# Two-layer cross-attention: bf16 one-hot selection with three bf16 terms, a second PSUM bank for the values, and work in other slots

## The diff under test

- Selection: the one-hots are bf16, and kv1 holds each float32 value as the sum of three bf16 terms (high, middle, low). Each selected 128x128 block is now three bf16 matmuls that add up in PSUM, in place of one float32 matmul.
- The terms: ScalarE copies each projected half twice (bf16 high term, and float32 into the new kvf), GpSimd subtracts, ScalarE writes the middle term, GpSimd subtracts again for the low term.
- Banks: pairs of batches take turns in ps_s (even) and ps_tok (odd) for the values, their transposes and the normalising. Selections of v of odd batches go to ps_tok. The second half of the projection of k and v goes to ps_l, and its matmul from step 4 to step 3.
- Slots: the copies of a projection go from steps 4 and 5 to 3 and 4; the squares of the context from steps 1 and 2 to steps 6 and 7 of the group before; the context load one group earlier; the rsqrt of the context (crs) from step 3 to 1; the copy of layer 0's v stands ahead of the copy of onT.
- y isn't a tile any more: the sum is written into xb.

```diff
@@ -111,11 +111,12 @@
         vpad = [sb(f"vpad{i}", [P, GROUP, H, 32]) for i in range(2)]
-        kv1 = sb("kv1", [P, 4 * GROUP, 2 * P])
+        kv1 = sb("kv1", [P, 4 * GROUP, 3, 2 * P], BF16)
+        kvf = sb("kvf", [P, 2, 2, 2 * P])
         cssq = [sb(f"cssq{i}", [P, GROUP]) for i in range(2)]
...
         crs = [sb(f"crs{i}", [P, GROUP]) for i in range(2)]
-        onehot = [sb(f"onehot{i}", [P, 3, GT]) for i in range(2)]
+        onehot = [sb(f"onehot{i}", [P, 3, GT], BF16) for i in range(2)]
...
@@ -204,7 +204,19 @@
         def kv_bank(g, half):
-            return ps_prep if g else (ps_l, ps_s)[half]
+            if g == 0:
+                return (ps_l, ps_s)[half]
+            return (ps_prep, ps_l)[half]
+
+        def kv_term(g, half, t):
+            at = (GROUP * g + 2 * half) % (4 * GROUP)
+            return kv1[:, at:at + 2, t, :]
+
+        def select_bank(i, which):
+            return (ps_s, ps_tok)[which] if i % 2 else ps_l
+
+        def pair_bank(j):
+            return ps_tok if j % 2 else ps_s
...
@@ -343,8 +355,10 @@
                         max_rows(j)
-                if u == 5 and is_group(G + 2) and G >= -1:
-                    load_cg(G + 2)
+                if n == -8:
+                    load_cg(1)
+                if u == 5 and is_group(G + 3) and G >= -1:
+                    load_cg(G + 3)
                 if u == 6 and is_group(G):
@@ -405,6 +419,15 @@
                         pool.tensor_tensor(k3[:, 2, :], kf[:, :], k3[:, 1, :], ALU.subtract).then_inc(k_lo, 1)
+                if (u == 0 or u == 1) and is_group(G):
+                    g, half = G, u
+                    pool.wait_ge(kvf_ok, 2 * g + half + 1)
+                    pool.tensor_tensor(kvf[:, half, :, :], kvf[:, half, :, :], kv_term(g, half, 0), ALU.subtract).then_inc(kv_r, 1)
+                if (u == 2 or u == 3) and is_group(G):
+                    g, half = G, u - 2
+                    pool.wait_ge(kv_mid, 2 * g + half + 1)
+                    pool.tensor_tensor(kv_term(g, half, 2), kvf[:, half, :, :], kv_term(g, half, 1), ALU.subtract).then_inc(kv_lo, 1)
+
                 if u == 3 or u == 7:
@@ -420,17 +443,17 @@
                         pool.wait_ge(c0_ok, 1)
-                    need(pool, y_ok, g - 1)
+                    need(pool, tn_ok, g - 1)
                     pool.tensor_tensor(xb[g % 2][:, :, :], xres[g % 2][:, :, :],
...
-                if n == -9 or (u == 3 and is_group(G + 1) and G >= 0):
+                if n == -9 or (u == 1 and is_group(G + 1) and G >= 0):
                     g = max(G + 1, 0)
...
                     pool.wait_ge(cms_ok, g + 1)
-                    need(pool, kv1_ok, 2 * (g - 1))
+                    need(pool, kvf_ok, 2 * (g - 1))
                     pool.tensor_tensor(crs[g % 2][:, :], cms[:, :], m_half[:, :], ALU.pow).then_inc(crs_ok, 1)
@@ -540,8 +563,10 @@
                 need(pe, m_ok, j)
-                if j == 0:
-                    pe.wait_ge(kv1_ok, 1)
+                if j % 2 == 0:
+                    need(pe, kvf_ok, min(2 * (j // 2 + 1), 2 * NG))
+                else:
+                    pe.wait_ge(kvf_ok, 1)
                 if j % 2 == 0:
...
@@ -582,7 +607,8 @@
                 elif g:
-                    pe.wait_ge(kv1_ok, 2 * g + 1)
+                    need(pe, m_ok, min(2 * g, NP))
+                    need(pe, prodk_ok, GROUP * (g - 3) + 3)
                 bank = kv_bank(g, half)
@@ -594,19 +620,21 @@
                 pe.wait_ge(exp_ok, 4 * (j + 1))
-                if j == 0:
+                if j % 2 == 0:
+                    pe.wait_ge(kvf_ok, 2)
+                    need(pe, prodk_ok, GROUP * (g - 1))
+                else:
                     pe.wait_ge(c0_ok, 1)
-                if j % 2 == 0:
                     need(pe, y_ok, g)
-                else:
-                    pe.wait_ge(on_ok, j)
+                    need(pe, prodv_ok, GROUP * (g - 1))
+                bank = pair_bank(j)
                 for i in range(2):
...
                                 at = 1024 * c + 512 * e + P * k
-                                last = nc.tensor.matmul(ps_tok[32 * k:32 * k + 32, 2 * P * i + P * c:2 * P * i + P * (c + 1)],
+                                last = nc.tensor.matmul(bank[32 * k:32 * k + 32, 2 * P * i + P * c:2 * P * i + P * (c + 1)],
                                                         vpad[g % 2][:, b % GROUP, 2 * (4 * c + k) + e, :],
...
@@ -629,10 +657,11 @@
                 g, i = b // GROUP, b % GROUP
-                bank = ps_s if i % 2 else ps_l
+                bank = select_bank(i, which)
                 for j in range(3):
-                    last = nc.tensor.matmul(bank[:, P * j:P * (j + 1)], onehot[g % 2][:, j, S * i:S * (i + 1)],
-                                            kv1[:, b % (4 * GROUP), P * which:P * (which + 1)], start=True, stop=True)
+                    for t in range(3):
+                        last = nc.tensor.matmul(bank[:, P * j:P * (j + 1)], onehot[g % 2][:, j, S * i:S * (i + 1)],
+                                                kv1[:, b % (4 * GROUP), t, P * which:P * (which + 1)], start=(t == 0), stop=(t == 2))
                 return last
@@ -640,7 +669,7 @@
                     pe.wait_ge(oh2_ok, g + 1)
-                    pe.wait_ge(kv1_ok, 2 * (g + 1))
+                    pe.wait_ge(kv_lo, 2 * (g + 1))
                     need(pe, m_ok, min(2 * (g + 2) + 2, NP))
@@ -656,7 +685,9 @@
                     need(pe, m_ok, min(2 * (g + 2) + 3, NP))
-                elif i >= 2:
+                elif i == 1:
+                    pe.wait_ge(y_ok, min(g + 2, NG))
+                else:
                     pe.wait_ge(prodv_ok, b - 1)
@@ -679,6 +710,7 @@
                     if is_group(G - 3):
+                        pe.wait_ge(on_ok, min(2 * G - 1, NP))
                         pe.wait_ge(o1_ok, 2 * (G - 2))
@@ -704,14 +736,13 @@
                         project_kv(G + 1, 0)
+                        project_kv(G + 1, 1)
                     if is_group(G - 1):
...
                         values(2 * G)
-                    if is_group(G + 1) and G >= 0:
-                        project_kv(G + 1, 1)
                     if 0 <= 2 * G + 2 < NP:
...
@@ -777,10 +808,16 @@
                 bank = kv_bank(g, half)
+                need(act, kv_lo, 2 * (g - 1) + half + 1)
                 for i in range(2):
-                    last = act.activation(kv1[:, (GROUP * g + 2 * half + i) % (4 * GROUP), :], bank[:, 2 * P * i:2 * P * (i + 1)],
-                                          ACT.Copy, scale=crs[g % 2][:, 2 * half + i:2 * half + i + 1])
-                last.then_inc(kv1_ok, 1)
+                    src, at = bank[:, 2 * P * i:2 * P * (i + 1)], 2 * half + i
+                    act.activation(kv1[:, (GROUP * g + at) % (4 * GROUP), 0, :], src, ACT.Copy, scale=crs[g % 2][:, at:at + 1])
+                    last = act.activation(kvf[:, half, i, :], src, ACT.Copy, scale=crs[g % 2][:, at:at + 1])
+                last.then_inc(kvf_ok, 1)
+
+            def middle_kv(g, half):
+                act.wait_ge(kv_r, 2 * g + half + 1)
+                act.activation(kv_term(g, half, 1), kvf[:, half, :, :], ACT.Copy).then_inc(kv_mid, 1)
...
@@ -832,13 +869,15 @@
                     copy_kv(0, 1)
-                if (u == 4 or u == 5) and is_group(G + 1) and G >= 0:
-                    copy_kv(G + 1, u - 4)
+                if (u == 3 or u == 4) and is_group(G + 1) and G >= 0:
+                    copy_kv(G + 1, u - 3)
+                if u == 1 and is_group(G):
+                    middle_kv(G, 0)
                 if (u == 0 and is_group(G - 1)) or (u == 4 and is_group(G)):
...
                     need(act, tok_ps, j)
-                    act.activation(pvs[:, :, :].rearrange("p a n -> p (a n)"), ps_tok[:, :], ACT.Copy).then_inc(pvs_ok, 1)
+                    act.activation(pvs[:, :, :].rearrange("p a n -> p (a n)"), pair_bank(j)[:, :], ACT.Copy).then_inc(pvs_ok, 1)
                 if u == 0 and is_group(G - 3):
@@ -850,14 +889,16 @@
                         act.activation(mTs[j % 2][:, :], ps_l[0:4 * T, 0:2 * P], ACT.Copy).then_inc(m_ok, 1)
-                if (u == 1 or u == 2) and is_group(G + 1) and G >= 0:
-                    square(G + 1, range(2 * u - 2, 2 * u))
+                if u >= 6 and is_group(G + 2) and G >= -1:
+                    square(G + 2, range(2 * u - 12, 2 * u - 10))
+                if u == 2 and is_group(G + 1) and G >= 0:
+                    copy_v(G + 1)
                 if u == 2 and is_group(G - 1):
...
                     act.activation(onT[:, :], ps_tok[:, :], ACT.Copy).then_inc(onT_ok, 1)
-                if u == 2 and is_group(G + 1) and G >= 0:
-                    copy_v(G + 1)
+                if u == 2 and is_group(G):
+                    middle_kv(G, 1)
                 if u == 5 and is_group(G - 1):
```

(23 more changed lines are left out.)

## What the kernel has to compute

```python
# layer 0
attn = jnp.einsum('bhqd,bhkd->bhqk', qh, kh) / jnp.sqrt(jnp.float32(dk))
attn = jnp.where(mask[:, None, None, :] == 0, jnp.float32(-1000000000.0), attn)
scores = jax.nn.softmax(attn, axis=-1)
out = jnp.einsum('bhqk,bhkd->bhqd', scores, vh)
...
x = out + residual
mu = jnp.mean(x, axis=-1, keepdims=True)
var = jnp.mean(jnp.square(x - mu), axis=-1, keepdims=True)
return (x - mu) / jnp.sqrt(var + 1e-05) * ln_gamma + ln_beta
# layer 1
q = split(rmsnorm(x_tokens, gamma_q) @ Wq.T)
kn = rmsnorm(ctx, gamma_kv)
k = split(kn @ Wk.T)
v = split(kn @ Wv.T)
mask = (jnp.abs(ctx_pos - ctx_index_per_token[:, :, None]) <= 1)[:, None]
scores = jnp.einsum('bhqd,bhkd->bhqk', q, k) / math.sqrt(hd)
w = jnp.square(jax.nn.relu(scores))
w = jnp.where(mask, w, 0.0)
denom = jnp.maximum(w.sum(-1, keepdims=True), EPS_DEN)
out = jnp.einsum('bhqk,bhkd->bhqd', w / denom, v)
return x_tokens + out @ Wo.T
```

## Baseline

| what | value |
|---|---|
| time, median of 3 (range) | 299.24 us (299.21 to 300.67) |
| the profiled execution: its time, its span | 296.93 us, 295.1 us |
| busy in the span: PE, DVE, ACT, POOL | 225.5, 199.2, 154.9, 157.5 us |
| busy from 150 to 180 us (30 us): PE, DVE, ACT, POOL | 26.87, 23.63, 20.03, 17.98 us |
| granted TensorE clock there, in the whole span | 1.00, 0.90 |
| q projection (L559) of two groups in turn starts at | 140.50 and 169.35 us, 28.85 us apart |
| ACT idle ahead of the exponentials (L792), waiting for PE, in the span | 38.2 us |
| DVE idle ahead of the row maxima (L903), waiting for PE, in the span | 33.1 us |

### One profiled run, no edit

One profiled execution on the slowest core, in us unless ns is written; L12 is line 12 of the kernel. 1 busy time (PEld: TensorE's weight loads), 2 busy tenths in 40 slices (PEclk: granted clock), 3 DMA queues, 4 the chain that ended last, 5 costly groups with the idle time before them and its releaser, 6 DMA issues.

```text
span 295.1 us, 7565 instructions
## 1 busy us (share of the span) xinstructions
PE 225.5 (76%) x2978; PEld 178.6 (61%) x2978; DVE 199.2 (68%) x325; ACT 154.9 (52%) x308; POOL 157.5 (53%) x225
## 2 busy tenths in 40 slices
PE   3507389698799789978997899787887978916734
PEld 1106237466578676867786668676776767816633
DVE  7735955546668778777877787777876575764630
ACT  2134258648858577657665756664765456122000
POOL 8991125016383649365936592567337538449140
PEclk9857758869989999999999999999999999978965
DMA  5599235435335352544253424321010300100101
GB/s 145 176 242 203 61 113 165 143 94 152 111 103 170 92 129 58 147 108 129 59 153 102 128 75 109 95 74 34 24 41 2 83 28 2 39 0 1 37 3 36
DMA packets 33003, 27.03 MB, mean 92 GB/s; under 512 B 3158, under 2 KB 30662, under 8 KB 32966
## 3 DMA queue, kind: packets, MB, share of 16 engines
q1 hardware_dynamic: 31094, 24.96, 30.9%
q10 hardware_dynamic: 1872, 1.58, 2.4%
HBM read 11.51 MB, written 2.12 MB: 46 GB/s over the span
## 4 chain that ended last, share of the span: by engine, by line
PE 28%; POOL 23%; DVE 21%; issue 18%; ACT 5%; SPq 2%; DMA 2%; POOLq 1%; DVEq 0%; ACTq 0%
DVE negm L903 8%; PE ps_s L634 4%; PE ps_tok L609 4%; POOL o L470 3%; PE ps_l L634 3%; PE ps_prep L577 3%; POOL x L483 3%; POOL tg L480 3%; DVE prod L937 2%; POOL tg L488 2%; PE ps_b L516 2%; POOL crs L434 2%; PE ps_prep L559 2%; PE ps_a L536 2%; POOL rstd L454 2%
## 5 line engine op out<-in xcount | busy, mean ns | idle before, releaser
L903 DVE TENSOR_REDUCE negm<-ps_a 128x8 f32<-128x1024 f32 x60 | 73.2, 1219 | 33.1 <-PE ps_a L536 33.1
L792 ACT ACTIVATE probs<-ps_b 128x1024 f32<-128x1024 f32 x64 | 65.2, 1019 | 38.4 <-PE ps_b L516 38.2
L609 PE MATMUL ps_tok<-probs,vpad 128*32 128x128 f32 x1024 | 32.3, 280 | 9.8 <-DVE y L1005 9.7
L609 PEld LDWEIGHTS ps_tok<-probs,vpad 128*32 128x32 f32 x1024 | 28.1, 113 | 16.0 <-issue 15.5
L634 PE MATMUL ps_l<-kv,onehot 128*128 128x128 f32 x192 | 29.1, 290 | 6.9 <-DVE prod L937 6.1
L634 PEld LDWEIGHTS ps_l<-kv,onehot 128*128 128x128 f32 x192 | 25.2, 200 | 9.0 <-DVE prod L937 7.4
L634 PE MATMUL ps_s<-kv,onehot 128*128 128x128 f32 x192 | 28.6, 287 | 1.3 <-DVE outg L985 1.3
L516 PE MATMUL ps_b<-qst,kst 64*128 64x128 bf16 x512 | 26.5, 225 | 4.0 <-ACT probs L792 2.1
L536 PE MATMUL ps_a<-kst,qst 62*128 62x128 bf16 x480 | 25.1, 227 | 2.5 <-DVE negm L903 2.5
L634 PEld LDWEIGHTS ps_s<-kv,onehot 128*128 128x128 f32 x192 | 25.3, 201 | 2.2 <-DVE outg L985 2.1
L516 PEld LDWEIGHTS ps_b<-qst,kst 64*128 64x128 bf16 x512 | 15.1, 97 | 14.2 <-issue 6.9
(11 more groups left out here) (118 smaller groups left out, 498.4 us busy)
## 6 DMA issues: line engine op xcount, KB each, us to landing
qst<-q SPq DMA_DIRECT2D x48, 128.0 KB, 2.6
kst<-k SPq DMA_DIRECT2D x36, 128.0 KB
xT<-in_xT_dram SPq DMA_DIRECT2D x8, 256.0 KB, 3.2
cT<-in_ctxT_dram SPq DMA_DIRECT2D x8, 256.0 KB, 3.0
cg<-in_ctx_dram SPq DMA_DIRECT2D x8, 256.0 KB, 4.2
xres<-in_x_dram SPq DMA_DIRECT2D x8, 256.0 KB, 4.4
out_dram<-outg SPq DMA_DIRECT2D x8, 256.0 KB, 2.7
kst<-k ACTq DMA_DIRECT2D x12, 128.0 KB
```

Source lines behind the costliest of these rows:

```text
L609: last = nc.tensor.matmul(ps_tok[32 * k:32 * k + 32, 2 * P * i + P * c:2 * P * i + P * (c + 1)], vpad[g % 2][:, b % GROUP, 2 * (4 * c + k) ...
L792: act.activation(probs[b % 3][:, 1024 * c:1024 * (c + 1)], ps_b[:, :], ACT.Exp, scale=SCALE).then_inc(exp_ok, 1)
L903: nc.vector.tensor_reduce(negm[j % 2][:, b % 2, :, 4 * c:4 * c + 4], max_bank(i)[:, :].rearrange("p (e t k) -> p e t k", e=2, t=4), AX.X, ...
```

## Measured

The kernel now needs 2.6% less time.

| what | before | after |
|---|---|---|
| median time (range) | 299.23 us (293.01 to 300.67, 4 runs) | 286.17 us (285.7 to 287.45, 4 runs) |
| profiled execution: time, span | 296.93, 295.1 us | 285.76, 284.0 us |
| ratio, with its 95% interval | | 0.9741 (0.9691 to 0.9791) |

The kernel became faster. The medians lie 4.4% apart and the ratio says 2.6%: executions of the kernel before range over 7.7 us, the longer ones at a lower granted clock (beside the experiments, 294.13 to 294.91 us at 0.931 to 0.938, 298.67 to 301.57 us at 0.885 to 0.926), and the ratio compares with the shorter ones, against which the gain is about 7.6 us (286.17/0.9741 = 293.8, an estimate). The two profiled executions are 11.2 us apart, and that is the difference explained here; most of what follows goes by the length of one group in the middle of the span, where both have the full clock.

A forecast was written before the change was run, and what follows sets the result against it. TensorE, busy about nine tenths of a 28.85 us group, was taken to bound it. Terms 0.5 + 1.56 - 0.5, about 1.5 us in each of seven groups: 299.2 - 10.7 gives 288.5 us, 8 times in 10 between 282 and 298.

The forecast's parts named there:

- The selection: On TensorE, nine bf16 products take 0.54 us, not 0.67; 1.0 us over eight selections a group, about half exposed: 0.5 us.
- the rival of dearer selections: Weight loads not hidden, a selection takes 1.0 us; group loses 2.6, gains 1.1; about 310 us; slower by over 0.5%: 0.12.
- The product itself: On TensorE, a full 128x128 bf16 product costs what a pair of score products does, 0.06 us.
- The bank: Even pair's values wait 1.56 us a group for y, behind VectorE; in their own bank they don't.
- The added work: ScalarE 2.9 us more a group, its doubled copy taking back about 0.5 us; GpSimd's 4.6 us expected to fit.
- The step from the group to the kernel: About 1.5 us of 28.85 in each of seven full groups, 10.7 us off 299.2 us.
- The start: Start of the run, outside the seven full groups: little gain expected there, as at the end.

## Afterwards

### Why the prediction was right, and where its reasons were not

The prediction was 288.5 us, between 282 and 298, with a chance of 0.81 for faster. Measured: 286.17 us, ratio 0.9741 (0.9691 to 0.9791). It said that a group of four batches would lose 1.5 of 28.85 us; it lost 1.92.

**Main cause.** TensorE, the engine that is busy nine tenths of the time, no longer stands for 1.56 us a group ahead of the values of the even pair of batches, waiting for VectorE's sum y; and its selections became cheaper by more than the work added for them costs. With another bank for these values and the new slots, but the float32 selection, a group took 27.31 us in place of 28.84. The nine bf16 products without the work for their terms brought it to 26.29 us, and that work put back 0.63 us: 26.92 us, the whole change.

The wait goes in either of two ways: the bank takes away what it waits for, and the slots put the projection of the second half (0.86 us on TensorE) into it. So what each part is worth hangs on the order. Bank first: 1.63 us for the bank (the kernel took 288.53 us), -0.10 for the slots, 0.39 for the selection with its added work. Slots first: 0.87 us for the slots (293.24 us), 1.06 for the selection with its added work (287.6 us), and nothing for the bank. No run puts the slots back in the finished kernel.

**The selection: mis-sized.** The prediction gave 0.13 us for each of eight selections, and let only half of the sum count, 0.5 us, without saying why; for the rival of dearer selections it counted the whole sum. A selection went from 0.67 to 0.51 us, 0.16 us or 1.3 us a group, and two kernels that differ in it alone (bank and slots new, no work for the terms) are 1.02 us a group apart, 27.31 and 26.29. This is the term that failed: four fifths of what was taken off TensorE came back, and not half of a smaller sum. The product itself was sized well, 0.06 us expected and 0.057 measured (0.51/9). The rival, by which weight loads of full bf16 products aren't hidden and a selection takes 1.0 us, fell.

**The bank: sized right, but not needed in the finished kernel.** The prediction booked 1.56 us, the wait of the values for y, and alone on the kernel before the bank takes 1.63 us off a group, to 27.21 us. Undone in the kernel after, it costs nothing: 26.91 us a group. The prediction did not price the projection moved from behind the values to ahead of them, which fills 0.86 us of the same wait. What is left of the wait, 0.69 us, is hidden, because the transposition behind the values can't start before ScalarE's doubled copy of the projected half has ended: it starts 0.26 us behind that end with the bank undone, and 0.25 us behind it in the kernel after. With the work for the terms left out the bank is worth 0.61 us again (26.90 against 26.29).

**The added work: right.** Predicted were 0.5 us a group for ScalarE's doubled copy ahead of the transposition, and nothing for GpSimd's 4.6 us. The trace shows TensorE waiting 0.67 us there. Without the second copy, the middle and low terms and the subtractions a group took 26.29 us, 0.63 us less. GpSimd, busy for 25.13 of 30 us, adds nothing to that; no run took its passes away alone.

**The sum.** Predicted were 0.5 for the selection, 1.56 for the wait and -0.5 for the added work; measured are 1.02, 1.53 (28.84 to 27.31, bank and slots together) and -0.63, which make 1.92. That the slots were left out of the sum did no harm, because they buy the same wait as the bank; the prediction did not see that, and here it was lucky. The difference to the forecast (1.56, told as about 1.5) is 0.52 us more for the selection, less 0.13 us for the added work and 0.03 us at the wait.

The step from the group to the kernel was rough. The 10.7 us taken off are neither seven times 1.5 (10.5) nor seven times 1.56 (10.9). The trace has four groups that gained 1.92 each, 7.7 us, and not seven; two ahead of them gained 3.8 us, partly at a higher granted clock (0.94 from 60 to 90 us, 0.89 before). The start, said to give little, took 2.2 us, and the end gave 1.8 us. And the prediction started from 299.2 us: by the medians it forecast 3.6% less where 4.4% came, and by the ratio, 2.6% came. So the closeness of 288.5 to 286.17 us is in part luck.

The Trainium skill, in TensorE: Matmul & The Clock Gate, section Back-to-back issue gap, gives about 81 ns a product for streams of weight loads and matmuls with 128 moving columns. By that a selection would take 0.73 us, an estimate from that page (nine times 81 ns), and the change would have lost on TensorE, where the float32 selection took 0.67 us. The trace doesn't agree: it has 57 ns at the granted clock 1.00, and the measurement decides.

### What to carry to other kernels

A wait in front of one instruction can be got rid of in several ways: take away what it waits for, or put other work into it. The gains don't add up, so price them together, and try each both alone and undone in the finished kernel before it is called a cause: here another bank is worth 1.63 us alone and nothing in company. When a wait goes, look for the wait that ends just behind it on another engine; here 0.69 us for VectorE's sum and 0.67 us for ScalarE's copy stood for one another. On an engine that is busy nine tenths of the time, don't halve the work that is taken off it without a reason; here four fifths of it came back (1.02 of 1.3 us a group).

### What the runs showed of the hardware

Full 128x128 bf16 products, each with its own weight load of 98 ns (median), follow each other every 57 ns (0.51/9) at granted clock 1.00, so the loads run beside earlier products and each other. The weight loads of the selections in the kernel after, min/median/max in ns:

```profile
L663 PEld LDWEIGHTS ps_l<-kv,onehot x288: 95/98/152, 89.9 to 272.9; 128*128 128x128 bf16 x144
```

A pair of the 64-row score products takes about as long as one of these products, 0.06 us (0.24 us for four pairs). A float32 product of 128x128 costs 0.223 us (0.67/3), 3.9 times as much, so three bf16 terms win by a quarter. In the end phase, where the granted clock is 0.77 (240 to 270 us), some selections run at the lower level of 1.2 GHz. Timeline of PE of the kernel after there:

```profile
253.38 1.11 PE L650 MATMUL ps_prep<-ident,tn 128*128 128x128 f32 x4 [4.14 <-ACT tn L909]
254.29 1.17 PE L663 MATMUL ps_l<-kv,onehot 128*128 128x128 bf16 x9
255.25 1.17 PE L663 MATMUL ps_tok<-kv,onehot 128*128 128x128 bf16 x9
...
267.01 0.68 PE L663 MATMUL ps_l<-kv,onehot 128*128 128x128 bf16 x9 [0.65 <-DVE prod L967]
267.52 0.67 PE L663 MATMUL ps_tok<-kv,onehot 128*128 128x128 bf16 x9
```

The selection at 254.29 us takes 0.96 us, 1.9 times the one at 267.01 us (0.51 us); the granted clock is 0.50 from 254 to 256 us, and 1.00 from 267 to 268 us. TensorE had stood idle for 4.14 us shortly before the slow ones.
